# Second pass of a graph layer: units split three ahead of TensorE instead of two

### What does this kernel compute?

```python
def reference(x, adj, ...):              # x 4096 x 128, adj 4096 x 4096, f32
    h = relu(layernorm(x))
    S = (h @ W_l) @ (h @ W_r).T
    x = x + adj @ h + gamma * (softmax(S) @ h @ W_h @ W_g)
    h = relu(layernorm(x))
    scale = sum(d_list * filt * d_list, axis=0)
    return x + adj @ (scale[:, None] * (adj @ (h @ weight))) + bias
```

### What does the change do?

In the second pass a new function `prepared` says which units are split in turn y. Up to the turn before y = TAIL + 2 it is y + 2 as before; in turn TAIL + 2 both y + 2 and y + 3; after it y + 3. ScalarE's `high2` and VectorE's `low2` go by it. The ring, its waits, and everything else in the turns stay.

```diff
@@ second pass, program orders
+        def prepared(y):
+
+            first, last = (y + 2 if y <= TAIL + 2 else y + 3), (y + 2 if y < TAIL + 2 else y + 3)
+            return [u for u in range(first, last + 1) if 0 <= u < TWO]
@@ VectorE
                 for y in second_units(n):
-                    if 0 <= y + 2 < TWO:
-                        low2(y + 2)
+                    for u in prepared(y):
+                        low2(u)
                     if y - 2 in done_at:
                         rows_done(done_at[y - 2][0])
@@ ScalarE
                 for y in second_units(n):
-                    if 0 <= y + 2 < TWO:
-                        high2(y + 2)
+                    for u in prepared(y):
+                        high2(u)
                     if y in done_at:
                         take2(done_at[y][0])
                     if y - 1 in done_at:
```

### What does the profiler show before the change?

One profiled execution on the slowest core, in us unless ns is written; L12 is line 12 of the kernel. 1 busy time (PEld: TensorE's weight loads), 2 busy tenths in 40 slices (PEclk: granted clock), 3 DMA queues, 4 the chain that ended last, 5 costly groups with the idle time before them and its releaser, 6 DMA issues.

```text
span 1090.6 us, 14834 instructions
## 1 busy us (share of the span) xinstructions
PE 1056.0 (97%) x5266; PEld 877.0 (80%) x5266; DVE 840.8 (77%) x1336; ACT 720.4 (66%) x1033; POOL 331.4 (30%) x151
## 2 busy tenths in 40 slices
PE   4799999999999999999999999999999999999998
PEld 3588888888888888888888888887878888887776
DVE  5868788788778878878788787778885666588886
ACT  4756667657666667666666756857884555577774
POOL 0454545545544545445445545101000000000000
PEclk7899999999999999999999999999999999999999
DMA  9368978968978879889789788787997776699991
GB/s 204 94 164 218 236 193 201 281 182 215 259 193 219 245 203 229 225 210 242 206 212 250 218 210 306 255 356 322 411 349 301 261 277 229 236 351 390 384 360 39
DMA packets 120729, 270.95 MB, mean 248 GB/s; under 512 B 8016, under 2 KB 94800, under 8 KB 113232
## 3 DMA queue, kind: packets, MB, share of 16 engines
q1 hardware_dynamic: 115760, 267.77, 80.0%
q10 hardware_dynamic: 4896, 2.23, 0.7%
HBM read 195.00 MB, written 74.97 MB: 248 GB/s over the span
## 4 chain that ended last, share of the span: by engine, by line
PE 82%; DVE 7%; ACT 5%; issue 3%; ACTq 1%; POOL 0%; DMA 0%; DVEq 0%
PE bank L941 15%; PE bank L953 10%; PE bank L966 5%; PE bank L968 5%; PE bank L981 5%; PE bank L983 5%; PE bank L967 5%; PE bank L982 5%; PE bank L1048 4%; PE bank L1050 4%; PE bank L1049 4%; PE bank L1053 4%; PE bank L1055 4%; PE bank L1054 3%; ACT asplit L801 1%
## 5 line engine op out<-in xcount | busy, mean ns | idle before, releaser
L366 POOL TENSOR_TENSOR asplit<-turned,asplit 128x1024 fp32r<-128x1024 f32 x128 | 306.5, 2395 | 321.3 <-ACT asplit L733 321.3
L742 ACT ACTIVATE probT<-bank 128x512 fp32r<-128x512 f32 x256 | 138.9, 595 | 191.7 <-PE bank L953 191.4
L495 DVE TENSOR_SCALAR_CACHE_REDUCE slots<-bank 128x1024 f32<-128x1024 f32 x128 | 156.4, 1222 | 107.0 <-PE bank L941 104.9
L941 PE MATMUL bank<-keys,qsplit 128*128 128x512 f32 x768 | 203.2, 401 | 6.3 <-DVE slots L495 4.9
L521 DVE TENSOR_TENSOR probT<-bank,probT 128x512 fp32r<-128x512 f32 x256 | 163.3, 678 | 25.4 <-ACT probT L742 24.0
L941 PEld LDWEIGHTS bank<-keys,qsplit 128*128 128x128 f32 x768 | 144.3, 192 | 37.6 <-DVE slots L495 3.0
L515 DVE STREAM_TRANSPOSE turned<-adj_raw 128x1024 f32<-128x1024 f32 x128 | 158.9, 1242 | 1.9 <-DMA adjT<-turned 1.6
L733 ACT ACTIVATE asplit<-turned 128x1024 fp32r<-128x1024 f32 x128 | 135.4, 1058 | 34.0 <-PE bank L983 33.3
L751 ACT ACTIVATE slots<-slots,small 128x1024 f32<-128x1024 f32 x128 | 147.7, 1154 | 4.0 <-DVE small L502 3.9
L953 PEld LDWEIGHTS bank<-ident,slots 128*128 128x128 f32 x1024 | 119.3, 140 | 18.1 <-ACT slots L751 1.4
L953 PE MATMUL bank<-ident,slots 128*128 128x128 f32 x1024 | 132.6, 272 | 1.0 <-ACT slots L751 1.0
(11 more groups left out here) (156 smaller groups left out, 1783.2 us busy)
## 6 DMA issues: line engine op xcount, KB each, us to landing
adj_raw<-in_adj_dram SPq DMA_DIRECT2D x128, 512.0 KB, 8.6
adjT<-turned SPq DMA_DIRECT2D x128, 512.0 KB, 5.4
slots<-adjT SPq DMA_DIRECT2D x32, 2048.0 KB, 9.6
adj_raw<-adjT SPq DMA_DIRECT2D x24, 2048.0 KB, 9.6
xw_dram<-xw_new SPq DMA_DIRECT2D x14, 256.0 KB, 8.0
xb<-in_x_dram SPq DMA_DIRECT2D x32, 64.0 KB, 6.3
x_dram<-xb SPq DMA_DIRECT2D x8, 256.0 KB, 6.3
keys<-xw_dram SPq DMA_DIRECT2D x2, 1024.0 KB, 11.6
```

Of the source, the lines that this page charges most:

```text
L366: nc.gpsimd.tensor_tensor(a_lo[n % 2], turned[n % NT], a_hi[n % 2].bitcast(f32), ALU.subtract)\
L495: nc.vector.tensor_scalar(slot[slot_of[b][j][i]], scores_of(n)[:, :], -1.0, None, ALU.mult, ALU.min, accum_out=pmin[:, v:v + 1]).then_inc( ...
L941: last = mm(sco_ps[:, 512 * f:512 * (f + 1)], a, k[:, col:col + 512], start=s, stop=e)
```

### How long did it take before?

| | before |
|---|---|
| median of three runs | 1092.99 us |
| the profiled execution, its time | 1092.39 us |
| its span | 1090.6 us |
| TensorE matmul busy | 1056.0 us (97%) |
| VectorE busy | 840.8 us (77%) |
| ScalarE busy | 720.4 us (66%) |
| granted clock, mean | 0.989 |

### What happened to the run time?

Run time stayed within half a per cent, up by 0.35%.

The changed kernel takes 1096.22 us (median of six runs, 1094.01 to 1099.49), the kernel before 1092.74 us beside it (1091.74 to 1093.38). The ratio is 1.0035, 95% interval 1.0018 to 1.0052: slower by 3.5 us. Of the runs of the kernel before that stand beside the first four experiments, one of 20 was in a slower state (1188.9 us, granted clock 0.851); their median is 1091.66 us with it and 1091.44 us without it, and the ratios leave it out.

A forecast was written before the change was run, and what follows sets the result against it. The prediction took TensorE to bound the kernel beyond the seam, losing time in short waits. It summed 1093.0 + 8.0 (late copies) + 1.0 (output stalls) = 1102.0 us, 8 in 10 between 1098.0 and 1106.0.

The forecast's parts named there:

- "Three ahead" starts no split earlier in steady state: Second-pass splits: each still waits for the end of the unit four before it; no gain in steady state.
- The copy late by 0.53 us, 15 times, 8.0 us: At 15 of 16 finished blocks the accumulator's copy to uT follows a split, ending 0.61 us too late for TensorE.
- 0.08 us to be regained in the pipeline: At each finished block, about 0.08 us of the copy's 0.61 us lateness is recovered, leaving some 0.53 us lost.
- The waits behind the output stores: Seven TensorE stalls, 0.88 us in the one cited, for a split held behind ScalarE's 2.08 us of store issue.
- the starting point: Time of the kernel before, taken as 1093.0 us, to which the forecast added its costs.
- The output stalls stay: At seven output blocks, late split and needing unit both move by one; each stall perhaps 0.1 us longer, 1 us total.
- Backlog at the last blocks may add a little: At the last blocks, backlog from the output-store stalls may add a little; no size given.

The follow-up runs named there:

- the first four experiments: Copy ahead of split again in changed kernel, 1087.89 us; copy late alone in kernel before, 1093.55; changed order on ScalarE alone, 1088.99; on VectorE alone, 1104.23 us.

### Why was the prediction wrong?

The direction was right and the main mechanism too; the sum was not: 1102.0 us was forecast, with 1098.0 us as the lower end, and 1096.22 us was measured. A gain of 3.3 us, which the forecast had put at nothing, is the largest part of the miss.

**The cause of the slowdown.** The late copy turned the change into a loss. In the changed order ScalarE runs the split that the end of a unit releases before it copies the finished accumulator to uT, so TensorE's transposes start late. In the traces the gap at the transposes grew from 0.36 to 0.85 us, 15 times, 7.4 us. With the copy alone put back ahead of the split, the changed kernel took 1087.89 us, 3.8 us less than the kernel before (1091.66 us beside it) instead of 3.5 us more.

**"Three ahead" starts no split earlier in steady state, because the ring keeps its four buffers: right.** Away from the finished blocks a split begins 0.04 to 0.10 us after the modelled end of the unit four before it, in both traces (units 88 to 96). What changed lies behind 15 of the 16 finished blocks.

**The copy late by 0.53 us, 15 times, 8.0 us: right, slightly too large.** It measured 0.49 us each, 7.4 us. Of the 0.61 us by which the copy would end too late, the forecast took 0.08 us to be regained in the pipeline; no row shows that term. In the trace after, the four weight loads of the transposes took 0.42 us once uT was there, against 0.58 us before. The sum rested on the reading that ScalarE works strictly in program order. The Trainium skill ("TensorE: Matmul & The Clock Gate", Step-by-step) says of TensorE that it "is the *only* engine that reorders"; the trace agrees for ScalarE, where the copy starts 0.97 us after the split in front of it though both were released by the same unit.

**The waits behind the output stores as the only loss that the new order could remove: this is the step that failed.** There was another. After the eight blocks whose z is written, the split of the unit four further stood behind ScalarE's scaling of z, and the low part of the unit five further stood behind VectorE's z work. In the kernel before, VectorE's timeline shows it:

```profile
814.32 1.23 DVE L606 TENSOR_TENSOR asplit<-adj_raw,asplit 128x1024 fp32r<-128x1024 f32 x1 [1.11 <-ACT asplit L801]
815.46 1.12 DVE L618 SCALAR_TENSOR_TENSOR stat_lo<-bank,scale,stat_hi 128x128 fp32r<-128x128 f32 x4
816.50 1.21 DVE L606 TENSOR_TENSOR probT<-adj_raw,probT 128x1024 fp32r<-128x1024 f32 x1
```

TensorE's weight load for that probT unit is the one that waits:

```profile
817.76 0.19 PEld L1048 LDWEIGHTS bank<-probT,keys 128*128 128x128 f32 x1 [0.55 <-DVE probT L606]
```

In the changed order the same low part goes ahead of the z work (L623, after):

```profile
814.88 1.22 DVE L611 TENSOR_TENSOR probT<-adj_raw,probT 128x1024 fp32r<-128x1024 f32 x1 [1.03 <-ACT probT L806]
816.02 1.12 DVE L623 SCALAR_TENSOR_TENSOR stat_lo<-bank,scale,stat_hi 128x128 fp32r<-128x128 f32 x4
```

The stall is gone, eight times, 3.3 us. Either engine's order nearly does it: with ScalarE's order alone changed none of the 3.3 us was left, with VectorE's alone 1.1 us. The wait stands among the weight loads' and not among the matmuls' waits, and the forecast had looked at the matmuls' alone.

The miss of 5.8 us adds up like this: 3.3 us of z stalls, 0.6 us by which the copy was put too dear, 0.6 us of output stalls, 0.3 us of the starting point (1093.0 us, where the kernel before measured 1092.74 us), and 1.0 us by which the medians differ less (3.5 us) than the second pass of the two traces (4.5 us). With the z stalls alone the sum would have been 1098.7 us, just inside the range.

**The output stalls stay, since the addition moves as far as the stores; 1 us more in all: right for this change.** They go from 5.5 to 5.9 us. That it was +0.4 us and not about +1.4 us is chance: a stall is as much longer as the four stores take longer to issue, and the issues took 13.7 us at the seven blocks of the trace after against 14.6 us before; at the same issue time each stall is about 0.2 us longer, an estimate from the stalls and issue times of the two traces. Where the stalls come from was shown by moving one side only: with the addition alone put back ahead of VectorE's split the changed kernel took 1089.22 us and these stalls were gone; with VectorE's order alone changed it took 1104.23 us and they were 17.1 us. So it is the addition, standing behind one more split, that keeps 5.9 us of stalls which ScalarE's new order alone leaves at 0. With only ScalarE's order changed, and the copy first, the kernel took 1082.36 us.

**"Backlog at the last blocks may add a little": it added nothing that shows.** The stalls of the last three output blocks were 0.84, 0.74 and 0.56 us, those of the first three 0.78, 0.74 and 0.78 us.

**A relief that the forecast didn't have.** The late copy alone, in the order of before, lengthened the transposes' gaps by 7.4 us, and the output stalls fell from 5.5 us to 0; the kernel was only 1.9 us slower, 1093.55 us. Some 1.6 us of the 5.5 us goes with store issues that were shorter in that trace; the rest is the pause, which lets TensorE come later to a split that isn't later itself. In the change this relief gives nothing: the output stalls were 5.9 us with the pauses and 6.0 us with the copy alone put back. There the split ahead of the addition is released by the unit that runs after the pause, so the addition moves with it: counted from the start of the unit at which the copy is made, the stores begin at 6.83 us with the pause and at 6.35 us without.

Left open: the runs of the changed kernel spread over 5.5 us, those of the kernel before over 1.6 us. Part of it goes with the mean granted clock (the three runs at 0.985 to 0.988 took 1096.41 to 1099.49 us, the three at 0.990 took 1094.01 to 1096.03 us), but no run here shows why the changed kernel should spread more.

### What carries over to other kernels?

When work is moved ahead in the program order of an engine, list everything that it now overtakes, on every engine, and ask of each whether TensorE waits for it next: here a copy of 0.6 us that was overtaken at 15 places cost 7.4 us, and z work that was overtaken at eight gave 3.3 us back. Take the bottleneck's waits from its weight loads as well as from its matmuls. Undo the overtaking one item at a time: of the four effects of this change two were gains and two were losses, and keeping only the gains was worth 0.9% (1082.36 us) where the whole was 0.35% slower.

### What did the runs show of the hardware?

ScalarE can issue stores while an operation of its own runs, but no further operation started until they were issued. With ScalarE's order alone changed, the addition was done in time: the four issues took 1.78 us and began 0.01 us after a split of 1.06 us had begun, so only some 0.7 us of them kept ScalarE idle (0.77 us before the next split). In the changed kernel they began after the split, and ScalarE was idle for 2.42 us. The Trainium skill ("DMA: Bandwidth & Descriptors", Issuing engines are not separate DMA queues) says that the time on the sequencer to start a DMA is usually small relative to the DMA. That agrees with the landing times here, 3.3 to 4.0 us of each store of the changed kernel against some 0.46 us to issue one (1.86 us for four), and yet the four together are longer than a unit of TensorE (1.36 us), which is why their place in the order counts.

The time of an issue isn't constant. Four stores of the same size took 1.79 to 2.59 us to issue at the seven output blocks of the kernel before and of the changed kernel, and TensorE's stall was as much longer: 0.46 us behind an issue of 1.79 us and 1.28 us behind one of 2.53 us in the kernel before, 0.74 us behind 1.82 us and 1.48 us behind 2.59 us in the changed kernel. Why some issues take longer stays open.

Pauses of TensorE don't simply add up either. With the copy alone made late, TensorE lost 0.49 us at a block's transposes and, five units later, no longer stalled (0.53 us in the kernel before, at the last block but one of the seven), since the work that it would have waited for was not behind the pause.
